# Bias by accumulating transfers, a joint Newton pass, and a re-ordered hand-over into the expert loop of an attention + MoE layer

## The chip, the cores and the metric

The kernel runs on one core of a Trainium2 chip. The metric is the device time of one execution in microseconds. Each kernel is timed in several runs and the median is given.

## The reference, cut to what matters

`x` has 8 × 512 tokens of 256 numbers. The layer is

```
x = x + attention(layernorm(x))        # ends with: out @ ow.T + ob
x = x + ffn(layernorm(x))
```

Attention works on the first 16 tokens of each batch only (`eff = min(ctx, HEAD) = 16`), in three iterations with a convergence test. For all other tokens its output before the last projection is zero, so there `x` only gains the row `ob`. These other tokens are 31 of the 32 tiles of 128 tokens. The ffn is a mixture of experts: a router (sigmoid of a 256 × 32 product, plus a bias) picks 4 of 32 experts per token (2 of 4 groups first), each expert is a gated MLP of width 128, and a shared MLP of width 256 is added for every token. All of it is float32.

## The kernel before, in words

Tokens are handled in 32 tiles of 128. Tile 0 holds the attention tokens. Tiles 1 to 31 come in five groups, `GROUPS_OF_TILES` (L50): (1,5), (5,9), (9,17), (17,25), (25,32). A tile's way:

1. **Statistics** (DVE, `statistic`, L1543). The bias `ob` is added to `x_sb` (`add_bias`, L1277), then `bn_stats` and `bn_aggr` (`moments`, L1284), then 1/sqrt. For groups 0 to 2 GpSimd takes the root (`inverse_root`, L692). For groups 3 and 4 DVE does it by itself (`newton`, L1300, 11 small instructions in a chain). The last instruction counts `norm_ready` up by one per group.
2. **Normalise, turn, route** (ACT `T`, PE `T`, ACT `L`, PE `L`; L798, L955, L812, L975). ACT waits for `norm_ready` of the group at its first tile, writes the normalised tile, PE transposes it, ACT keeps it, PE makes the router logits. From the 17th tile on, PE waits before each transpose until ACT has kept the last one.
3. **Shared MLP** (PE `G`, `U`, `D`; ACT `G`, `D`; DVE `U`, `A`).
4. **Stage and move** (ACT `S`, L829; GpSimd `move`, L743). ACT writes a tile four times, with the pair's number behind each row, and GpSimd scatters the four copies by indirect DMA to the rows of their experts in `slots_dram`. Move `n` handles tile `n+1`; move 31 handles tile 0. There are 32 moves of 4 transfers.
5. **Expert loop** (`u` = 0 to 136). SP loads 128 rows of one expert (`load_tile`, L588), PE transposes them (`turn_x`, L1175, two tiles ahead), multiplies by gate and up weights (L1192) and, one tile later, by the down weights (L1205). ACT copies the result to one of a ring of buffers (`keep_y`, L915, which waits for the scatter that last used that buffer), and GpSimd scatters it to `pairs_dram` (`scatter`, L762). Late in the loop SP also loads finished rows back (`load_rows`, L609) and DVE adds them up (L1816).

Attention itself is interleaved with 1 to 4. Its 23 steps pass from PE to DVE (or ACT) and back. What each engine does between two steps stands in hand-written tables, `FILL_PE`, `FILL_ACT` and `FILL_DVE` (L156 to L235); each engine executes its own table strictly in order. In `FILL_DVE`, `N0` to `N2` are bias, moments and Newton of group 3, `N3` to `N5` those of group 4, `N6` the shift of group 2, `R` pieces of the routing, `U` the shared MLP's product.

The places around the change:

- `place_of` (L75) gives the buffer of loop tile `u`. For `u` below `FIRST_LAPS` (L72) it uses 8 places, afterwards 16. Tiles 24 to 31 are the first to use places 8 to 15, which until then are the source of moves 24 to 30. `load_tile` therefore waits for them in full: `if not before_in_place(u): sp.wait_ge(moved[r], 16 * len(MOVED[r // TOPK]))` (L597). A tile whose place was used before waits for that tile's transpose, and for u - 16 at or above `KEPT` = 63 also for its scatter's landing (L596).
- `SOON` (L138) says how many scatters of the loop GpSimd does ahead of the last moves: `for u in range(SOON.get(n - 1, 0), SOON.get(n, 0)): scatter(u)` ahead of `move(n)` (L774). GpSimd is in order, so each scatter there puts the last moves off. SP waits for move 31 ahead of load 32 (`EARLY` = 32, L633).
- At `u` = 79, 84, 90 and 96 (`LOAD_AT`, L134) SP also issues two `load_rows`, behind the load of that tile.

Of the kernel before, what the change touches and what calls it, by code (L numbers as in the profile page):

```python
# [25 lines left out]
ALU = mybir.AluOpType  # L26
# [3 lines left out]
P = 128  # L30
BATCH, CTX, D = 8, 512, 256
# [3 lines left out]
TT = TOKENS // P  # L35
# [14 lines left out]
GROUPS_OF_TILES = [(1, 5), (5, 9), (9, 17), (17, 25), (25, 32)]  # L50
# [17 lines left out]
RING = MOVES * TOPK  # L68
NARROW = 24


FIRST_LAPS = RING + RING // 2  # L72


def place_of(u):  # L75

    return u % (RING // 2) if u < FIRST_LAPS else u % RING

# [40 lines left out]
def outs_used(k, n):  # L119
# [15 lines left out]
assert STAGES[:2] == [PARTS[0][1] - 1, PARTS[1][1] - 1] and STAGES[3] == BEFORE_END and DONE_BY[3] < FIXED  # L135
assert all(at - RING + 1 >= DONE_BY[[2 * pair + 2 <= t for t in STAGES].index(True)] for pair, at in enumerate(LOAD_AT))
assert SUM_AT[-1] + TOPK <= FIXED and LOAD_AT[-1] < FIXED
SOON = {TT - 3: 4, TT - 2: 9, TT - 1: 14}  # L138
RANK_STEP = 2
STAGE_IN_LOOP = {0: 25, 2: 26, 5: 27, 8: 28, 11: 29, 15: 30, 18: 31}  # L140
ADD_IN_LOOP = {1: 12, 7: 13, 13: 14, 17: 15}
# [67 lines left out]
]  # L209
FILL_DVE = [  # L210
    "R0 R0 N6 R0 R0 R0 R0 P0 P1 P2 R0 R0 N0 U0 N1 N2 U1",
    "N3 N4 N5 R1 R1 R1",
    "R1 R1 R1 U2 U3",
    "R1",
    "U4 R1",
# [64 lines left out]
def build_program(nc, x, qkvo, gate_up, down, sh_gate_up, sh_down, router, rows, cols, local, out,  # L280
                  tokens_dram, pairs_dram):
    ctx = ExitStack()
    with ctx:
        def sb(name, shape, dt=F32):
            return ctx.enter_context(nc.sbuf_tensor(name, shape, dt))

        def sem(name):
            return ctx.enter_context(nc.semaphore(name))
# [8 lines left out]
        x_sb = sb("x_sb", [P, TT, D])  # L297
# [21 lines left out]
        rstd = sb("rstd", [P, TT])  # L319
# [14 lines left out]
        def row(name):  # L334
            a, n = ROW_AT[name]
            return row_sb[:, a:a + n]
# [84 lines left out]

        att_x_in = sem("att_x_in")
        x_in = [sem(f"x_in{g}") for g in range(len(GROUPS_OF_TILES))]
        ob_in = sem("ob_in")
        router_in = sem("router_in")
        small_in = sem("small_in")
# [11 lines left out]
        norm_ready = sem("norm_ready")  # L438
# [238 lines left out]
        def _(pool):  # L677
# [14 lines left out]
            def inverse_root(what):  # L692

                rstds[0] += 1
                pool.wait_ge(var_ready, rstds[0])
                a, b = (0, 1) if what == 1 else what
                pool.tensor_tensor(rstd[:, a:b], var_e[:, a:b], half[:, a:b], ALU.pow).then_inc(rstd_ready, 1)
# [40 lines left out]
            assert made[0] == N_CONSTS  # L738
            for what in ROOTS[3:]:
                inverse_root(what)  # L740


            def move(n):  # L743
# [18 lines left out]
            def scatter(u):  # L762
                pool.wait_ge(y_ready, u + 1)
                if u < KEPT:
                    pool.wait_ge(ids_kept, u + 1)
                pool.indirect_dma_start(out=pairs_dram,  # L766
                                        out_offset=bass.IndirectOffsetOnAxis(
                                            ap=(kept_ids[:, u:u + 1] if u < KEPT else
                                                xg[:, place_of(u), D:ROW].bitcast(I32)), axis=0),
                                        in_=yb[out_of(u)], in_offset=None, bounds_check=PAIRS - 1,  # L770
                                        oob_is_err=False).then_inc(scattered[out_of(u)], 16)

            for n in range(TT):
                for u in range(SOON.get(n - 1, 0), SOON.get(n, 0)):  # L774
                    scatter(u)
                move(n)
            for u in range(SOON[TT - 1], FIXED):
                scatter(u)
# [472 lines left out]
        def _(dve):  # L1251
            done = [0]

            def seq(ins):

                done[0] += 1
                ins.then_inc(dve_seq, 1)
                dve.wait_ge(dve_seq, done[0])
# [18 lines left out]
            def add_bias(g):  # L1277

                a, b = GROUPS_OF_TILES[g]
                dve.wait_ge(x_in[g], 16)  # L1280
                seq(dve.tensor_tensor(x_sb[:, a:b, :], x_sb[:, a:b, :],
                                      row("ob").unsqueeze(1).to_broadcast([P, b - a, D]), ALU.add))
# [259 lines left out]

            def statistic(k):  # L1543

                a, b = GROUPS_OF_TILES[3 + k // 3 % 2]
                if k in (0, 3):
                    add_bias(3 + k // 3)
                elif k in (1, 4):
                    moments(3 + k // 3)
                elif k == 6:  # L1550
                    shifts(*GROUPS_OF_TILES[2])
                else:
                    seq(dve.tensor_scalar(var_e[:, a:b], mv[:, a:b, 1:2].rearrange("p t a -> p (t a)"), EPS, None, ALU.add))
                    newton(rstd[:, a:b], var_e[:, a:b], half_root[:, 0:b - a])
                    dve.scalar_tensor_tensor(shift[:, a:b], mv[:, a:b, 0:1].rearrange("p t a -> p (t a)"), -1.0,
                                             rstd[:, a:b], ALU.mult, ALU.mult).then_inc(norm_ready, 1)

            def prepare(k):

# [369 lines left out]
```

## Time and profile before

| | us |
|---|---|
| median of 3 runs (lowest, highest) | 442.76 (441.08, 446.77) |
| the profiled execution | 442.9 |
| its span on the core | 441.1 |
| PE busy | 363.4 (82%) |
| DVE busy | 303.3 (69%) |
| GpSimd (POOL) busy | 301.9 (68%) |
| ACT busy | 238.5 (54%) |

Read it as two halves. Up to about 180 us the engines prepare: statistics, routing, attention, shared MLP, moves. From there to about 411 us runs the expert loop, where PE is busy nearly all the time; then come the last sums and stores. An average over both hides what limits each: the busy shares of PE, DVE and POOL are close to one another. The views used below are the chain of work that ended last, the timelines of single engines (start in us, duration in us, line, operation, count, and in brackets the idle time before it and what ended it) and the list of transfers with the time to landing.

### The profile page before, as it was taken

The page shows a single profiled execution, that of the slowest core. Times are in us where ns is not written, and L with a number is a line of the kernel's source. Part 1 is how long each engine was busy: PE and PEld are TensorE (multiplying, and loading weights), DVE is VectorE, ACT ScalarE, POOL GpSimd, SP SyncE. Part 2 cuts the span into 40 slices and gives each one's busy share as a digit, 9 for nine tenths or more (in the row PEclk, how much of TensorE's full clock was granted, in tenths as well). Part 3 has the DMA queues.
Part 4 walks back from the last instruction along what each step waited for, and adds up shares of the span by engine and source line. Part 5 has one row for each costly group of instructions (what it writes and reads, how often), then busy time and mean ns, then how long its engine had stood idle before and what let it go on. Part 6 is the DMA issues. An engine that isn't in the chain of part 4 may idle for free.

```text
span 441.1 us, 9457 instructions
## 1 busy us (share of the span) xinstructions
PE 363.4 (82%) x2368; PEld 295.4 (67%) x2368; DVE 303.3 (69%) x1097; ACT 238.5 (54%) x612; POOL 301.9 (68%) x438
## 2 busy tenths in 40 slices
PE   0468899999788898799959999999999999999200
PEld 0354666757346455588849899999989989998200
DVE  3669995963997965367524468885477847887847
ACT  1454693578564656557725566556555656655100
POOL 5511888677887887877878777777777776666300
PEclk9999996999999999999989999999999999999855
DMA  7990233432228968778965885652798898997796
GB/s 168 250 332 24 90 115 115 155 119 92 111 103 330 397 243 273 266 234 274 291 200 170 274 241 152 186 173 97 255 308 282 293 328 278 340 292 250 264 309 214
DMA packets 47033, 98.01 MB, mean 222 GB/s; under 512 B 8697, under 2 KB 30846, under 8 KB 45696
## 3 DMA queue, kind: packets, MB, share of 16 engines
q1 hardware_dynamic: 33968, 62.70, 45.9%
q0 software_dynamic: 12720, 34.62, 21.1%
q8 instruction: 23, 0.38, 0.4%
q14 instruction: 34, 0.28, 0.2%
q10 hardware_dynamic: 288, 0.03, 0.1%
HBM read 53.93 MB, written 44.57 MB: 223 GB/s over the span
## 4 chain that ended last, share of the span: by engine, by line
PE 63%; DVE 15%; DMA 9%; issue 4%; ACT 3%; POOL 3%; SPq 1%; POOLq 0%; DVEq 0%; ACTq 0%
PE two_banks L1192 24%; PE two_banks L1205 12%; PE two_banks L1016 7%; PE two_banks L1179 6%; PE two_banks L1067 5%; DMA loopb<-slots_dram 3%; PE two_banks L971 3%; DVE x_sb L1816 3%; DMA slots_dram<-loopb,slot_i 2%; PE two_banks L965 2%; DMA gu_w<-pairs_dram 1%; DMA pairs_dram<-routing,loopb 1%; POOL pairs_dram L766 1%; PE two_banks L1151 1%; DVE loopb L1599 1%
## 5 line engine op out<-in xcount | busy, mean ns | idle before, releaser
L756 POOL DMA_INDIRECT slots_dram<-loopb,slot_i x128 | 129.0, 1008 | 49.3 <-issue 25.4
L1192 PE MATMUL two_banks<-routing,staged_w 128*128 128x128 f32 x1096 | 145.8, 276 | 0.1
L1192 PEld LDWEIGHTS two_banks<-routing,staged_w 128*128 128x128 f32 x1096 | 134.1, 193 | 0.4 <-ACT routing L908 0.4
L1205 PE MATMUL two_banks<-dn_w,routing 128*128 x274 | 83.3, 386 | 1.5 <-DVE routing L1802 1.3
L1802 DVE TENSOR_TENSOR routing<-routing,two_banks 128x128 f32<-128x128 f32 x137 | 39.1, 286 | 65.6 <-ACT routing L913 59.2
L1842 DVE COPY staged_w<-gu_w 128x512 f32 x137 | 62.2, 455 | 15.7 <-issue 12.4
L913 ACT ACTIVATE routing<-two_banks 128x128 f32<-128x128 f32 x137 | 38.0, 277 | 57.6 <-PE two_banks L1192 57.5
L1016 PE MATMUL two_banks<-gu_w,sgu_w 128*128 128x512 f32 (+1 forms) x128 | 63.1, 624 | 3.1 <-DVE loopb L1599 2.3
L1179 PE MATMUL two_banks<-ident,loopb 128*128 128x128 f32 x274 | 52.9, 275 | 10.3 <-DMA loopb<-slots_dram 8.9
L908 ACT ACTIVATE routing<-two_banks 128x256 f32<-128x256 f32 x137 | 52.0, 380 | 13.3 <-PE two_banks L1179 13.3
L766 POOL DMA_INDIRECT pairs_dram<-routing,loopb x44 | 45.7, 1038 | 17.4 <-issue 15.3
L1179 PEld LDWEIGHTS two_banks<-ident,loopb 128*128 128x128 f32 x274 | 38.0, 142 | 26.0 <-DMA loopb<-slots_dram 10.7
L1205 PEld LDWEIGHTS two_banks<-dn_w,routing 128*128 128x128 f32 x274 | 41.8, 193 | 3.4 <-issue 3.0
L766 POOL DMA_INDIRECT pairs_dram<-routing,stats x33 | 35.0, 1059 | 9.7 <-issue 7.3
L841 ACT ACTIVATE loopb<-x_sb,shift,rstd 128x1024 f32<-128x1024 f32 x32 | 39.5, 1234 | 2.8 <-DMA slots_dram<-loopb,slot_i 2.7
L1016 PEld LDWEIGHTS two_banks<-gu_w,sgu_w 128*128 128x128 f32 x128 | 24.0, 203 | 25.2 <-issue 18.4
L923 ACT ACTIVATE routing<-two_banks 128x256 f32<-128x256 f32 x77 | 29.6, 384 | 13.9 <-PE two_banks L1205 13.9
L965 PE MATMUL two_banks<-ident,gu_w 128*128 128x128 f32 x62 | 14.8, 337 | 22.2 <-POOL gu_w L736 15.9
L1067 PE MATMUL two_banks<-sdn_w,loopb 128*128 128x256 f32 x124 | 30.2, 386 | 3.2 <-ACT gu_w L880 1.3
L965 PEld LDWEIGHTS two_banks<-ident,gu_w 128*128 128x128 f32 x62 | 9.8, 183 | 28.5 <-POOL gu_w L736 15.8
L1067 PEld LDWEIGHTS two_banks<-sdn_w,loopb 128*128 128x128 f32 x124 | 22.6, 190 | 8.5 <-issue 3.5
L766 POOL DMA_INDIRECT pairs_dram<-sgu_w,loopb x20 | 20.0, 999 | 8.2 <-issue 7.5
(302 smaller groups left out, 514.6 us busy)
## 6 DMA issues: line engine op xcount, KB each, us to landing
loopb<-slots_dram SPq DMA_DIRECT2D x137, 128.5 KB, 2.8
routing<-pairs_dram SPq DMA_DIRECT2D x14, 512.0 KB, 5.3
loopb<-pairs_dram SPq DMA_DIRECT2D x10, 512.0 KB, 4.4
slots_dram<-blank SPq DMA_DIRECT2D x33, 136.0 KB, 27.1
gu_w<-in_gate_up SPq DMA_DIRECT2D x2, 2048.0 KB, 10.7
gu_w<-pairs_dram SPq DMA_DIRECT2D x8, 512.0 KB, 7.8
gu_w<-in_gate_up SPq DMA_DIRECT2D x6, 512.0 KB
x_sb<-in_x SPq DMA_DIRECT2D x2, 1024.0 KB, 13.9
```

Of the source, the lines that this page charges most:

```text
L756: pool.indirect_dma_start(out=slots_dram, out_offset=bass.IndirectOffsetOnAxis(ap=slot_i[:, at:at + 1], axis=0), in_=xg[:, r, :] if n < TT ...
L766: pool.indirect_dma_start(out=pairs_dram, out_offset=bass.IndirectOffsetOnAxis(ap=(kept_ids[:, u:u + 1] if u < KEPT else xg[:, place_of(u) ...
L841: act.activation(rows_of[:, :, 0:D], x_sb[:, t, :].unsqueeze(1).to_broadcast([P, TOPK, D]), ACT.Identity, bias=shift[:, t:t + 1], scale=rs ...
L908: act.activation(xT[:, u % 2], turn_ps[u % 2], ACT.Copy).then_inc(xT_ready, 1)
L913: act.activation(silu[:, u % 2, 0:I], bank[2 + u % 2][:, 0:I], ACT.Silu).then_inc(silu_done, 1)
L1016: ins = pe.matmul(o[:, 0:n], weights[:, m, c, :], xnT[:, 4 * q:4 * q + n // P, c, :], start=(c == 0), stop=(c == KC - 1))
L1067: ins = pe.matmul(pair_y_ps[:, i, :], pair_hid[:, m, t:t + P], sdn_w[:, m, :], start=(m == 0), stop=(m == 1))
L1179: ins = pe.transpose(turn_ps[u % 2][:, c, :], xg[:, place_of(u), c * P:(c + 1) * P], ident[:, :])
L1192: ins = pe.matmul(bank[2 + u % 2][:, m * P:(m + 1) * P], staged_w[:, u % 2, c, m * I:(m + 1) * I], xT[:, u % 2, c, :], start=(c == 0), sto ...
L1205: ins = pe.matmul(y_ps(u), hid[:, u % 2, 0:P], w, start=True, stop=True)
L1802: dve.tensor_tensor(hid[:, u % 2, 0:I], silu[:, u % 2, 0:I], bank[2 + u % 2][:, I:2 * I], ALU.mult).then_inc(hid_ready, 1)
L1842: dve.tensor_copy(staged_w[:, u % 2].rearrange("p c i -> p (c i)"), gu_w[:, bass.ds(ids[first][u % EIDS], 1)].rearrange("p a c i -> p (a c ...
```

## The change

Six edits in three places:

- `FIRST_LAPS` goes from 24 to 32. Tiles 24 to 31 use the first 8 places once more.
- `SOON` goes from 4, 9, 14 to 2, 5, 8. Eight scatters instead of 14 stand ahead of move 31 (2, 3 and 3 ahead of moves 29, 30, 31).
- The bias of groups 3 and 4 is added by two accumulating transfers that GpSimd issues after its roots, and `add_bias` is not called for these groups. DVE waits for each before `bn_stats`.
- One Newton pass takes both groups together, and `norm_ready` goes up by 2 behind it. `N4` (moments of group 4) moves ahead of the first wait for attention, `N5` (the joint pass) stays behind it.
- `Z0` and `Z1`, two dummy ACT instructions that ask for the Silu table, go.
- In `FILL_ACT`, `L20` goes ahead of `S5`.

```
-FIRST_LAPS = RING + RING // 2
+FIRST_LAPS = 2 * RING
-SOON = {TT - 3: 4, TT - 2: 9, TT - 1: 14}
+SOON = {TT - 3: 2, TT - 2: 5, TT - 1: 8}
 FILL_ACT:
-    "L14 G1 L15 T16 T17 L16 T18 L17 Z0 C1 G2 L18 D0 T19 S4 T20 T21 T22 L19 D1 S5 L20 Z1 L21 L22 T23 G3 L23 T24 "
+    "L14 G1 L15 T16 T17 L16 T18 L17 C1 G2 L18 D0 T19 S4 T20 T21 T22 L19 D1 L20 S5 L21 L22 T23 G3 L23 T24 "
 FILL_DVE:
-    "R0 R0 N6 R0 R0 R0 R0 P0 P1 P2 R0 R0 N0 U0 N1 N2 U1",
-    "N3 N4 N5 R1 R1 R1",
+    "R0 R0 N6 R0 R0 R0 R0 P0 P1 P2 R0 R0 U0 N1 U1 N4",
+    "N5 R1 R1 R1",
 @block.gpsimd, behind the last inverse_root:
+            for g, (a, b) in list(enumerate(GROUPS_OF_TILES))[3:]:
+                pool.wait_ge(ob_in, 16)
+                pool.wait_ge(x_in[g], 16)
+                pool.dma_start(x_sb[:, a:b, :], row("ob").unsqueeze(1).to_broadcast([P, b - a, D]), accum_op=ALU.add
+                               ).then_inc(bias_added[g - 3], 16)
 statistic(k):
-                a, b = GROUPS_OF_TILES[3 + k // 3 % 2]
-                if k in (0, 3):
-                    add_bias(3 + k // 3)
-                elif k in (1, 4):
+                a, b = GROUPS_OF_TILES[3][0], TT
+                if k in (1, 4):
+                    dve.wait_ge(bias_added[k // 3], 16)
                     moments(3 + k // 3)
 ...
                     dve.scalar_tensor_tensor(shift[:, a:b], mv[:, a:b, 0:1].rearrange("p t a -> p (t a)"), -1.0,
-                                             rstd[:, a:b], ALU.mult, ALU.mult).then_inc(norm_ready, 1)
+                                             rstd[:, a:b], ALU.mult, ALU.mult).then_inc(norm_ready, 2)
```

## Rows read from the trace of the kernel before

**Rows 1.** The page: the chain that ended last, shares of the span by engine.

```profile
PE 63%; DVE 15%; DMA 9%; issue 4%; ACT 3%; POOL 3%; SPq 1%; POOLq 0%; DVEq 0%; ACTq 0%
```

**Rows 2.** Timeline of PE in the loop: start us, duration us, then [idle before <-releaser].

```profile
228.60 0.69 PE L1179 MATMUL two_banks<-ident,loopb 128*128 128x128 f32 x2 [5.49 <-DMA loopb<-slots_dram]
229.08 1.92 PE L1192 MATMUL two_banks<-routing,staged_w 128*128 128x128 f32 x8
...
243.76 0.44 PE L1179 MATMUL two_banks<-ident,loopb 128*128 128x128 f32 x2 [1.09 <-DMA loopb<-slots_dram]
244.04 1.06 PE L1192 MATMUL two_banks<-routing,staged_w 128*128 128x128 f32 x8
...
324.45 1.06 PE L1192 MATMUL two_banks<-routing,staged_w 128*128 128x128 f32 x8
...
326.80 0.44 PE L1179 MATMUL two_banks<-ident,loopb 128*128 128x128 f32 x2 [0.86 <-DMA loopb<-slots_dram]
```

**Rows 3.** The chain in order of time, ahead of the stall: start us, us, what.

```profile
223.37 2.43 DMA slots_dram<-loopb,slot_i
...
226.28 2.28 DMA loopb<-slots_dram
```

**Rows 4.** Timeline of POOL: moves (L756) and scatters (L766).

```profile
238.69 0.96 POOL L756 DMA_INDIRECT slots_dram<-loopb,slot_i  x1
...
239.95 1.10 POOL L766 DMA_INDIRECT pairs_dram<-loopb,stats  x1 [0.19 <-DVE stats L1862]
...
307.26 0.98 POOL L766 DMA_INDIRECT pairs_dram<-routing,loopb  x1 [0.30 <-issue]
...
360.12 1.03 POOL L766 DMA_INDIRECT pairs_dram<-sdn_w,loopb  x1 [0.87 <-ACT sdn_w L923]
```

**Rows 5.** Timeline of SP's queue: tile loads (L599), merged.

```profile
249.53 60.71 SPq L599 DMA_DIRECT2D loopb<-slots_dram  x36
...
312.39 6.80 SPq L599 DMA_DIRECT2D loopb<-slots_dram  x5
...
321.29 6.71 SPq L599 DMA_DIRECT2D loopb<-slots_dram  x6
```

**Rows 6.** Transfers issued from 280 to 340 us: count, then median us to landing.

```profile
loopb<-slots_dram SPq DMA_DIRECT2D x30, 128.5 KB, 2.7
...
pairs_dram<-routing,loopb POOLq DMA_INDIRECT x15, 6.0
pairs_dram<-routing,stats POOLq DMA_INDIRECT x9, 2.5
```

**Rows 7.** Timeline of DVE, 41 to 60 us.

```profile
41.55 2.28 DVE L1281 TENSOR_TENSOR x_sb<-x_sb,row_sb 128x2048 f32<-128x2048 f32 x1
...
50.63 0.68 DVE L1599 TENSOR_TENSOR loopb<-loopb,two_banks 128x512 f32<-128x512 f32 x1
...
51.83 2.01 DVE L1281 TENSOR_TENSOR x_sb<-x_sb,row_sb 128x1792 f32<-128x1792 f32 x1
53.88 2.39 DVE L1288 BATCH_NORM_STATS2 stats<-x_sb 128x6 f32<-128x256 f32 x7
...
56.91 0.27 DVE L1553 TENSOR_SCALAR var_e<-mv 128x7 f32<-128x7 f32 x1
...
59.42 0.17 DVE L1555 SCALAR_TENSOR_TENSOR shift<-mv,rstd 128x7 f32<-128x7 f32 x1
```

**Rows 8.** Timeline of ACT, 48 to 51 us.

```profile
48.17 0.59 ACT L876 ACTIVATE loopb<-two_banks 128x512 f32<-128x512 f32 x1
...
50.75 1.09 ACT L809 ACTIVATE gu_w<-x_sb,shift,rstd 128x256 f32<-128x256 f32 x2 [1.43 <-DVE shift L1555]
```

**Rows 9.** Timeline of PE before the loop.

```profile
31.64 0.69 PE L965 MATMUL two_banks<-ident,gu_w 128*128 128x128 f32 x2 [3.81 <-ACT gu_w L809]
32.12 3.62 PE L1016 MATMUL two_banks<-gu_w,sgu_w 128*128 128x512 f32 x4
...
51.37 1.99 PE L1067 MATMUL two_banks<-sdn_w,loopb 128*128 128x256 f32 x8 [0.32 <-DVE loopb L1599]
53.20 0.38 PE L965 MATMUL two_banks<-ident,gu_w 128*128 128x128 f32 x2
```

**Rows 10.** Timeline of POOL: its wait for the first slots.

```profile
41.95 2.99 POOL L756 DMA_INDIRECT slots_dram<-loopb,slot_i  x1 [14.73 <-DVE slot_i L1392]
```

**Rows 11.** Transfers issued from 7.0 to 7.4 us: us to landing.

```profile
x_sb<-in_x SPq DMA_DIRECT2D x1, 896.0 KB, 22.7
```

More of the change, by code:

```diff
@@ L423, in build_program @@
         x_in = [sem(f"x_in{g}") for g in range(len(GROUPS_OF_TILES))]
+        bias_added = [sem(f"bias_added{g}") for g in (3, 4)]
         ob_in = sem("ob_in")
```

## The prediction

> **What bounds the kernel now.** I read the chain of work that ended last first. It lies mostly on PE [rows 1], so what counts is what holds PE up. Then I read PE's timeline through the loop for idle brackets. There is one large one, 5.49 us ahead of tile 24's transpose, and the matmuls right after it take 1.92 us where they take 1.06 us elsewhere: the array came back at its half clock [rows 2]. The chain says why. POOL issues the last transfer's group of move 30, it lands 2.43 us later, and only then does SP load tile 24, which takes 2.28 us more [rows 3]. At tile 32 comes a second, small wait of 1.09 us, behind move 31 [rows 2]. From there PE needs (324.45 - 244.04)/52 = 1.546 us per tile (tiles 31 to 83) without a stop. The third place is tile 85, 0.86 us.
>
> POOL's timeline shows what these waits hang on. From scatter 14, at 239.95, to scatter 63, at 307.26, it needs 1.37 us each, with never more than 0.3 us between two: it is behind PE and works off a queue. The first real idle bracket is 0.87 us, at 360.12 [rows 4]. PE is the bound, and POOL follows closely behind as the second. Where do they touch? Load u waits for the landing of scatter u - 16 from u = 79 on. The 36 loads that end at 310.24 are 44 to 79 [rows 5], so load 79 leaves at about 309.9. That is scatter 63's 307.26 plus its landing of 2.5 us [rows 4, 6], while PE transposed tile 63 some 17 us earlier. So from load 79 on SP runs at POOL's pace, not at PE's.
>
> **Part 1, tiles 24 to 31 in the first places, fewer scatters ahead of the last moves.** Load 24 now waits only for tile 16's transpose, long done, so the 5.49 us and the slow restart go. What is late next is load 32, which still needs move 31. Six scatters fewer stand ahead of it, each 0.98 + 0.30 = 1.28 us of POOL [rows 4], so its last transfer leaves at 238.69 - 7.7 = 231.0. From there to tile 32's transpose took 243.76 - 238.69 = 5.07 us [rows 2, 4], which gives 236.1. PE, without the stop, would be there at 228.60 - 5.49 + 8 x 1.546 = 235.5. So it waits 0.6 us and is **7.7 us ahead** of before at tile 32.
>
> Does it stay ahead? POOL does the same scatters and moves in another order, so scatter 14 and all after it keep their times (239.95, 307.26). Loads 79 and on keep theirs too. PE would want tile 79's transpose at 324.45 - 5 x 1.546 - 0.2 - 7.7 = 308.8, but load 79 leaves at 309.9 and lands 2.7 us later [rows 5, 6], at 312.6: the first 3.8 us are given back. Loads 80 to 84 leave from 312.4 to 319 [rows 5], bound by scatters that by now take 6.0 us to land [rows 6]. Load 85 leaves at 321.29, behind four loads of finished rows, and tile 85's transpose was at 326.80 because of it, already with PE waiting [rows 2, 5]. None of this hangs on PE. So at tile 85 PE is where it was, and from there on it is bound by its own pace to the end. **Net of part 1: 0.** The bounds are -7.7 (nothing given back) and +1.5: the gains come back as idle brackets of 3 us and more ahead of tiles 79 and 85, and a restart at half clock there costs, like the one at 229.08, 0.86 us in the eight gate and up matmuls and about as much in the rest of the tile [rows 2]. I take 0, since both fixed times above stand in the rows.
>
> **Part 2, statistics of groups 3 and 4.** DVE loses two bias adds (2.28 and 2.01 us) and one Newton pass, 59.42 - 56.91 + 0.2 = 2.7 us [rows 7]: 7.0 us of DVE work. But its order decides. Before, U1 stood behind bias, moments and Newton of group 3, at 50.63. Without the bias and the Newton pass DVE reaches it at 50.63 - 2.3 - 2.7 = 45.6. But U1 needs ACT's Silu, 48.17 + 0.59 = 48.8 [rows 8], which does not hang on DVE: U1 runs at 48.85, and 3.2 us of the saving is idle time. Behind it come the moments of group 4 and the copy for attention, then the joint pass. U1 and the copy took 51.83 - 50.63 = 1.20 us, moments to the start of the shift 59.42 - 53.88 = 5.54 us [rows 7]; 15 columns in place of 7 change nothing that such small instructions would show. The shift starts at 48.85 + 1.20 + 5.54 = 55.6.
>
> ACT waits for exactly this before it normalises the first tile of group 3. It started at 50.75 [rows 8] and now starts about 55.8, 5.0 us later, and stands in order behind that wait with everything else, the staging for POOL too. PE's transpose of that tile ran at 53.20, as it had waited for U1 and the product behind it (51.37) [rows 9]. Now it can run at 55.8 + 0.6 = 56.4: **3.2 us later**. Behind it on PE stand gate and up of the shared MLP and then attention's projections, so attention moves as well. DVE's own gain (group 1's routing 3.9 us earlier) does not help, as its next attention step waits for PE.
>
> PE idles some 3.4 us ahead of that transpose. After 3.81 us of idle time four gate matmuls took 3.62 us, about twice their later time [rows 9]: the array was at 1.2 GHz. I take 1.6 us for the restart, between nothing and the 1.8 us of that row, near its upper end as the idle times are alike. The Trainium skill (TensorE: Matmul & The Clock Gate, the table on matmul throughput) warns against idle gaps between bursts of matmuls, since the array falls back to half rate; by it the restart is charged, without it part 2 costs 3.2. The rows at 31.64 and 228.60 agree.
>
> Part 2 thus puts off everything behind it, POOL's start on the last part of the slots as well, by **+4.8 us**. I find no waiting on anything fixed in time before the loop that could absorb it. Bounds: 0, if a later half-clock phase of PE goes away in exchange, and +8 with a second one.
>
> **The accumulating transfers.** The trace has none. POOL is free from about 27.2 to 41.95 [rows 10]. The last group of x lands at 7.1 + 22.7 = 29.8 [rows 11]. An indirect transfer of 128 rows costs POOL 0.96 us [rows 4]; at that price per row, 1024 and 896 rows are 7.7 and 6.7 us, which ends at 41.7 to 42, just in time for the first move; at the low end they cost 1 us each. Landing: from 2.5 us (a scatter) to 22.7 us (the last load of x, in a crowd). DVE needs group 3 at about 42.3 and group 4 at 49.5. I take landing within 8 us of the issue, near the small end, since no other transfer runs then: nothing is paid, and for group 3 the 3.2 us ahead of U1 cover a late one. For group 4 there is no cover: each us beyond 49.5 is a us of the total.
>
> **The small edits.** Z0 and Z1 are 0.2 us each on ACT, beside waits. L20 ahead of S5 saves ACT's 1.4 us only if tile 20 is turned by then; before it had just been. Both 0.
>
> **The sum.** The profiled execution took 442.9 us (median of the runs 442.76, the same within 0.2): 442.9 + 0 + 4.8 = 447.7, **448 us**.
>
> **Rivals.**
> - *Late bias* (slower). The second accumulating transfer lands after 49.5 and N4 waits; ACT's normalising, PE and attention stand behind. It decides once landing takes over 8 us after a POOL issue that ends at 41.7. With two thirds of the 22.7 us it lands 7 to 8 us late: 456. Against it: the DMA engines are empty then. By the Trainium skill (DMA: Bandwidth & Descriptors, Anatomy of one DMA) a transfer from POOL takes about 2.0 us + bytes/436 GB/s, an estimate of 4.4 us, by which this rival would not occur; no row shows an accumulating one. 0.15.
> - *The head start stays.* SP's loads from 79 on turn out not to be tied to POOL, or POOL catches up sooner: 447.7 - 7.7 = 440. Against it stand load 79's time and POOL's gapless queue. 0.12.
> - *The prelude absorbs the delay* (a half-clock phase goes away, or ACT's wait is hidden): 443. 0.17.
> - *The stall at tile 24 is merely moved within tiles 24 to 32*: then too tile 85 decides, 448. 0.04.
> - The forecast, 444 to 452: 0.52.
>
> **Numbers.** 2% is 8.9 us, about what a measurement of this kernel can tell from no change: 434 and 451.6. Faster needs the head start kept and the prelude neutral at once (435) and a bit more: 0.05. Slower is the late bias and the upper end of the forecast: 0.18. The rest, 0.77, is within. The range from 438 to 455 takes in the kept head start and part of the late bias.
>
> **What would show it.** Right: no bracket at tile 24; tile 32's transpose 7 to 8 us sooner after the loop's start; new brackets of 2 to 4 us at tiles 79 and 85, and tile 85 as long after the loop's start as before; ACT's first tile of group 3 at 55 to 56 us; the loop starting 3 to 7 us later. Wrong: a bracket of DVE ahead of the moments of group 4, load 79 leaving earlier against the loop's start, or a loop that starts no later.

## The result, and the profile after

| | before | after |
|---|---|---|
| median | 443.0 us (4 runs) | 449.76 us (4 runs, 449.0 to 450.77) |
| the profiled execution | 442.9 | 449.0 |
| its span | 441.1 | 447.2 |
| granted clock of TensorE, mean | 0.960 | 0.943 |

The ratio is 1.0143, with an interval of 1.0073 to 1.0214: slower by more than the noise, while the interval leaves open whether by 2%. The forecast was 448. Ratios, here and below, are against the kernel before on the same chip and leave out runs more than 1.5% above a kernel's fastest, on one chip 19 of 35 runs of the kernel before, so that the four ratios taken there (medians 443.82, 438.29, 438.30 and 437.47) can be up to 0.3% too high.

The gate and up product of each loop tile is taken up by one DVE instruction (L1802 before, L1807 after), 137 of them. I read their starts off DVE's timeline; they serve as mileposts. After minus before, in us:

| milepost | before | after | difference | what happens since the last one |
|---|---|---|---|---|
| tile 0 | 182.37 | 188.68 | +6.3 | prelude |
| tile 22 | 223.03 | 230.45 | +7.4 | first loop tiles at half clock |
| tile 32 | 246.99 | 247.25 | +0.3 | the stall at tile 24 is gone: -7.2 |
| tile 84 | 328.48 | 337.99 | +9.5 | given back at 79 and 80: +9.3 |
| tile 136 | 410.37 | 419.11 | +8.7 | |
| end of the span | 441.1 | 447.2 | +6.1 | last sums, -2.6 |

**The prelude.** ACT's timeline in the kernel after; the wait is the last bracket:

```profile
48.50 0.60 ACT L882 ACTIVATE loopb<-two_banks 128x512 f32<-128x512 f32 x1
...
56.22 1.09 ACT L815 ACTIVATE gu_w<-x_sb,shift,rstd 128x256 f32<-128x256 f32 x2 [6.57 <-DVE shift L1560]
```

Before, the same normalising began at 50.75 after 1.43 us of waiting [rows 8]. DVE and PE after:

```profile
42.12 0.69 DVE L1604 TENSOR_TENSOR loopb<-loopb,two_banks 128x512 f32<-128x512 f32 x1 [0.51 <-PE two_banks L1022]
42.72 2.70 DVE L1294 BATCH_NORM_STATS2 stats<-x_sb 128x6 f32<-128x256 f32 x8
...
49.19 0.69 DVE L1604 TENSOR_TENSOR loopb<-loopb,two_banks 128x512 f32<-128x512 f32 x1 [3.08 <-ACT loopb L882]
49.79 2.38 DVE L1294 BATCH_NORM_STATS2 stats<-x_sb 128x6 f32<-128x256 f32 x7
...
56.01 0.17 DVE L1560 SCALAR_TENSOR_TENSOR shift<-mv,rstd 128x15 f32<-128x15 f32 x1
```

```profile
56.87 0.44 PE L971 MATMUL two_banks<-ident,gu_w 128*128 128x128 f32 x2 [3.68 <-ACT gu_w L815]
```

DVE did less work [rows 7] and delivered later: the shift of group 3, which ACT waits for, now comes out of one chain with group 4's, behind U1 (49.19), which waits 3.08 us for ACT's Silu. PE's transpose is at 56.87 instead of 53.20 [rows 9].

**The accumulating transfers**, in POOL's timeline, and then in the list of transfers issued from 27 to 32 us (the last number is the median time to landing in us):

```profile
27.12 1.82 POOL L745 DMA_DIRECT2D x_sb<-row_sb  x1
30.35 1.74 POOL L745 DMA_DIRECT2D x_sb<-row_sb  x1 [1.41 <-DMA x_sb<-in_x]
41.90 1.14 POOL L762 DMA_INDIRECT slots_dram<-loopb,slot_i  x1 [9.82 <-DVE slot_i L1398]
```

```profile
x_sb<-row_sb POOLq DMA_DIRECT2D x1, 1024.0 KB, 14.0
x_sb<-row_sb POOLq DMA_DIRECT2D x1, 896.0 KB, 15.4
```

The issue costs POOL 1.8 us each, inside a wait of 14.7 us it had anyway [rows 10]. The data is there at 27.12 + 14.0 = 41.1 and 30.35 + 15.4 = 45.8. DVE reads it at 42.72 and 49.79, and neither `bn_stats` row above has a bracket.

**The loop.** PE's timeline after:

```profile
185.06 0.69 PE L1185 MATMUL two_banks<-ident,loopb 128*128 128x128 f32 x2 [2.65 <-DMA loopb<-slots_dram]
...
186.41 1.91 PE L1198 MATMUL two_banks<-routing,staged_w 128*128 128x128 f32 x8
...
233.20 0.44 PE L1185 MATMUL two_banks<-ident,loopb 128*128 128x128 f32 x2 [0.72 <-DMA loopb<-slots_dram]
...
320.19 0.44 PE L1185 MATMUL two_banks<-ident,loopb 128*128 128x128 f32 x2 [2.94 <-DMA loopb<-slots_dram]
...
326.00 0.69 PE L1185 MATMUL two_banks<-ident,loopb 128*128 128x128 f32 x2 [3.42 <-DMA loopb<-slots_dram]
326.48 1.91 PE L1198 MATMUL two_banks<-routing,staged_w 128*128 128x128 f32 x8
329.47 1.91 PE L1198 MATMUL two_banks<-routing,staged_w 128*128 128x128 f32 x8
```

The brackets of 5.49 at tile 24 and 1.09 at tile 32 [rows 2] are gone (0.72 at tile 25 is what is left). New ones stand ahead of tiles 79 (2.94) and 80 (3.42). Behind the second, the eight gate and up matmuls took 1.91 us in each of two tiles where 1.06 is normal [rows 2]: the array had fallen to 1.2 GHz. SP's queue and POOL's timeline say what tiles 79 and 80 waited for:

```profile
229.95 88.40 SPq L600 DMA_DIRECT2D loopb<-slots_dram  x55
319.08 0.81 SPq L621 DMA_DIRECT2D loopb<-pairs_dram  x2
320.48 6.89 SPq L600 DMA_DIRECT2D loopb<-slots_dram  x5
```

```profile
213.54 1.00 POOL L772 DMA_INDIRECT pairs_dram<-routing,stats  x1 [0.19 <-issue]
...
247.55 1.24 POOL L772 DMA_INDIRECT pairs_dram<-loopb,stats  x1 [0.30 <-issue]
...
315.35 1.02 POOL L772 DMA_INDIRECT pairs_dram<-routing,loopb  x1 [0.30 <-issue]
```

The 55 loads that end at 318.35 are tiles 25 to 79. Scatter 14 left at 247.55 (before 239.95), scatter 63 at 315.35 (before 307.26) [rows 4]: POOL is 7.6 and 8.1 us later than before. PE had lost only 0.3 us by tile 32, ran into POOL's schedule and took over its delay. The five loads from 80 to 84 take 6.89 us, the same 1.4 us each as before [rows 5], and the chain of waits says how long tile 80's took to land (start us, us, what):

```profile
320.48 5.48 DMA loopb<-slots_dram
```

**The end.** PE's last instruction is 8.7 us later, the span 6.1. The missing 2.6 us lie in the last transfers of rows, which landed faster in this execution; the rows are of before, then of after:

```profile
gu_w<-pairs_dram SPq DMA_DIRECT2D x8, 512.0 KB, 7.8
```

```profile
gu_w<-pairs_dram SPq DMA_DIRECT2D x8, 512.0 KB, 6.4
```

Over all fourteen profiles this landing is 6.4 to 8.5 us, whatever the kernel, and the stretch from the start of PE's last product to the end goes from 27.7 to 32.1 us (30.3 before, 27.7 after). I count it as scatter between executions.

### The profile page after: what moved, and what is told of

Read it like the earlier page. It is cut to its first block, busy times and chain, and to the rows that moved or that the text cites. A ratio compares the mean times of both kernels' runs of the same rounds, so it can differ in the third digit from the quotient of the medians.

```text
span 447.2 us, 9446 instructions
## 1 busy us (share of the span) xinstructions
PE 367.7 (82%) x2368; PEld 298.2 (67%) x2368; DVE 297.7 (67%) x1082; ACT 238.5 (53%) x610; POOL 305.4 (68%) x440
## 4 chain that ended last, share of the span: by engine, by line
PE 61%; DVE 13%; DMA 6%; issue 6%; SPq 4%; POOL 4%; ACT 4%; DVEq 0%; POOLq 0%; ACTq 0%
PE two_banks L1198 22%; PE two_banks L1211 11%; PE two_banks L1022 8%; PE two_banks L1185 6%; PE two_banks L1073 4%; DMA loopb<-slots_dram 3%; PE two_banks L977 3%; POOL pairs_dram L772 3%; DVE x_sb L1821 3%; SPq L577 2%; PE two_banks L971 2%; DMA pairs_dram<-routing,loopb 2%; SPq L600 1%; DMA gu_w<-pairs_dram 1%; PE two_banks L1157 1%
## 5 line engine op out<-in xcount | busy, mean ns | idle before, releaser
L1198 PE MATMUL two_banks<-routing,staged_w 128*128 128x128 f32 x1096 | 148.5, 280 | 0.1
L1198 PEld LDWEIGHTS two_banks<-routing,staged_w 128*128 128x128 f32 x1096 | 136.8, 196 | 0.3 <-ACT routing L914 0.3
L1807 DVE TENSOR_TENSOR routing<-routing,two_banks 128x128 f32<-128x128 f32 x137 | 39.2, 286 | 70.4 <-ACT routing L919 63.6
L1211 PE MATMUL two_banks<-dn_w,routing 128*128 x274 | 84.2, 389 | 1.3 <-DVE routing L1807 1.2
L1022 PE MATMUL two_banks<-gu_w,sgu_w 128*128 128x512 f32 (+1 forms) x128 | 64.1, 633 | 3.0 <-DVE loopb L1604 2.2
L1185 PE MATMUL two_banks<-ident,loopb 128*128 128x128 f32 x274 | 54.3, 281 | 10.7 <-DMA loopb<-slots_dram 10.1
L815 ACT ACTIVATE gu_w<-x_sb,shift,rstd 128x256 f32<-128x256 f32 x31 | 17.4, 592 | 18.7 <-DVE shift L1280 12.2
```

The lines of the kernel that those rows point to most:

```text
L1022: ins = pe.matmul(o[:, 0:n], weights[:, m, c, :], xnT[:, 4 * q:4 * q + n // P, c, :], start=(c == 0), stop=(c == KC - 1))
L1185: ins = pe.transpose(turn_ps[u % 2][:, c, :], xg[:, place_of(u), c * P:(c + 1) * P], ident[:, :])
L1198: ins = pe.matmul(bank[2 + u % 2][:, m * P:(m + 1) * P], staged_w[:, u % 2, c, m * I:(m + 1) * I], xT[:, u % 2, c, :], start=(c == 0), sto ...
L1211: ins = pe.matmul(y_ps(u), hid[:, u % 2, 0:P], w, start=True, stop=True)
L1807: dve.tensor_tensor(hid[:, u % 2, 0:I], silu[:, u % 2, 0:I], bank[2 + u % 2][:, I:2 * I], ALU.mult).then_inc(hid_ready, 1)
```

## The experiments

Theory at the outset: part 1 (buffers and move order) gains 7 to 8 us at tile 32 and all of it is given back around 79 to 85, since loads from 79 on are tied to POOL's scatters; part 2's joint Newton pass makes ACT and PE late in the prelude and that arrives at the end; the transfers cost nothing. Main rivals: the head start is lost to something else; the accumulating transfers are the cost.

The table holds DVE's mileposts of the profiled executions, each against the kernel before. "Loop" is tile 22, the last one ahead of the stall.

| kernel | median us | ratio (interval) | loop | tile 32 | tile 84 | tile 136 |
|---|---|---|---|---|---|---|
| part 1 alone | 443.05 | 0.9984 (0.9928 to 1.0040) | -1.4 | -9.2 | -0.7 | -1.1 |
| part 2 alone | 447.54 | 1.0133 (1.0062 to 1.0204) | +5.1 | +6.4 | +5.6 | +5.2 |
| transfers, two passes | 442.13 | 1.0009 (0.9976 to 1.0042) | +1.5 | +1.9 | +2.9 | +1.7 |
| after + kept numbers | 445.65 | 1.0066 (1.0026 to 1.0105) | +6.9 | -1.1 | +4.2 | +4.4 |
| part 1 + kept numbers | 438.29 | 0.9960 (0.9912 to 1.0008) | -0.7 | -7.4 | -3.6 | -3.7 |
| + row loads later | 438.30 | 0.9927 (0.9880 to 0.9974) | -0.3 | -8.0 | -8.7 | -5.6 |
| + transfers | 437.47 | 0.9919 (0.9872 to 0.9966) | +2.5 | -4.8 | -5.5 | -2.4 |
| + store later | **435.13** | **0.9821 (0.9778 to 0.9863)** | -2.0 | -10.0 | -10.3 | -9.2 |
| that, joint pass | 442.21 | 1.0014 (0.9971 to 1.0056) | +5.9 | -2.2 | -2.7 | -1.5 |
| that, without part 1 | 442.37 | 1.0004 (0.9975 to 1.0034) | +1.1 | +1.4 | +0.3 | +1.8 |
| `FIRST_LAPS` alone | 443.82 | 1.0065 (1.0009 to 1.0120) | +1.2 | +3.2 | +2.4 | +2.1 |
| `SOON` alone | 443.69 | 1.0010 (0.9970 to 1.0051) | -2.3 | -9.0 | +0.7 | -0.2 |

### Part 1 alone

```
 kernel before, with
-FIRST_LAPS = RING + RING // 2
+FIRST_LAPS = 2 * RING
-SOON = {TT - 3: 4, TT - 2: 9, TT - 1: 14}
+SOON = {TT - 3: 2, TT - 2: 5, TT - 1: 8}
```

> The kernel before with part 1 alone (FIRST_LAPS 32 and SOON 2, 5, 8). My theory (the head start is given back to POOL): PE is 7 to 8 us ahead at tile 32 and level with before or up to 1.5 us late from tile 85 on, so 443 us, between 441 and 445; scatter 63 leaves when it did before. Rival (the head start is real and only the statistics cost it): 435 to 437 us, with no idle bracket of PE over 1 us ahead of tiles 79 to 85.

PE's timeline, brackets between 220 and 330 us:

```profile
223.79 0.44 PE L1179 MATMUL two_banks<-ident,loopb 128*128 128x128 f32 x2 [0.42 <-DMA loopb<-slots_dram]
...
310.72 0.44 PE L1179 MATMUL two_banks<-ident,loopb 128*128 128x128 f32 x2 [2.91 <-DMA loopb<-slots_dram]
...
315.93 0.69 PE L1179 MATMUL two_banks<-ident,loopb 128*128 128x128 f32 x2 [3.05 <-DMA loopb<-slots_dram]
...
326.10 0.44 PE L1179 MATMUL two_banks<-ident,loopb 128*128 128x128 f32 x2 [0.88 <-DMA loopb<-slots_dram]
```

Gained from loop to tile 32: 9.2 - 1.4 = 7.8 us. Given back by tile 84: 8.5 us. No difference in the time. The new brackets (tiles 79 and 80) add up to 6.0 us; the one at tile 85 stood there before (0.86) [rows 2]. The rest I put down to the slower matmuls behind them, without having isolated it. Scatter 63 left at 305.90 against 307.26, that is 1.4 us earlier, just like the loop's start: against the loop's own clock it left when it did before.

### Part 2 alone

```
 kernel after, with
-FIRST_LAPS = 2 * RING
+FIRST_LAPS = RING + RING // 2
-SOON = {TT - 3: 2, TT - 2: 5, TT - 1: 8}
+SOON = {TT - 3: 4, TT - 2: 9, TT - 1: 14}
```

> The changed kernel with part 1 undone (FIRST_LAPS 24, SOON 4, 9, 14): statistics, transfers and the small ACT edits stay. My theory (all of the slowdown is the later release of group 3's first tile): the loop starts 5 to 6 us later than before and the time is 448 to 450 us, the same as with both parts. Rival (the two parts need each other, or part 1 costs something too): 443 to 445 us, with the loop starting within 2 us of before.

ACT's timeline:

```profile
56.23 1.09 ACT L815 ACTIVATE gu_w<-x_sb,shift,rstd 128x256 f32<-128x256 f32 x2 [6.66 <-DVE shift L1560]
```

The stall at tile 24 is back (6.39 us), nothing is lost from 79 to 85, and the time is 1.3% above before: 447.5 where I had expected 448 to 450. By the ratios (1.0133 and 1.0143) that is nearly the whole loss of the change.

### The transfers with two Newton passes

```
 kernel after, with FILL_ACT, FIRST_LAPS and SOON of before, statistic(k) again one group at a time
 (norm_ready up by 1 each), still without add_bias, and
-    "R0 R0 N6 R0 R0 R0 R0 P0 P1 P2 R0 R0 N0 U0 N1 N2 U1",
-    "N3 N4 N5 R1 R1 R1",
+    "R0 R0 N6 R0 R0 R0 R0 P0 P1 P2 R0 R0 U0 N1 N2 U1",
+    "N4 N5 R1 R1 R1",
 (against before)
```

> The kernel before with the bias of groups 3 and 4 by the two accumulating transfers, but with its own order and two Newton passes (moments and Newton of group 3, then U1, then those of group 4 behind the first attention step). My theory (the transfers cost nothing, the joint pass is what delays): ACT starts group 3 at 48.7 to 49.5 us, PE's transpose of its first tile runs at 52 to 53 us, the loop starts as before or up to 2 us earlier, 441 to 443 us. Rival (the transfers themselves cost: they take DMA or SBUF time from others): 446 us or more, with the loop starting later although group 3 is released early.

ACT's timeline, the tile that waited until 56.2 with the joint pass:

```profile
49.60 1.08 ACT L815 ACTIVATE gu_w<-x_sb,shift,rstd 128x256 f32<-128x256 f32 x2
```

No bracket, and 1.15 us sooner than before [rows 8]. The time is that of before, within 0.4%. So neither the transfers nor their waits cost anything. Nor do they gain: 4.3 us of DVE work [rows 7] went, but PE's transpose of that tile ran at 53.08 against 53.20 [rows 9], since it waits for U1 as before. The loop's start is 1.5 us later than before, where I had expected it up to 2 us earlier; that is within the spread between executions described at the end.

The loss of part 2 is thus what this kernel lacks: the joint pass, with the small ACT edits that came with it. No run separates these two, but the traces do for the larger part: ACT's wait of 6.6 us for the shift stands ahead of all of these edits in ACT's order, so PE's later transpose is the joint pass alone.

### After, with the pair numbers of all fixed tiles kept

Load `u` waits for scatter `u` - 16 from 79 on because the buffer also holds the pairs' numbers, which the scatter reads. Here DVE keeps a copy for all 137 tiles, not for 63, and this wait goes.

```
+IDS_KEPT = FIXED
-                    if v < KEPT:
+                    if v < IDS_KEPT:
 (the same in scatter and where DVE copies the numbers)
```

> The changed kernel with one thing more: DVE copies the pair numbers of all 137 fixed tiles aside (before: of the first 63), so that no tile load of the fixed part waits for a scatter's landing. SP still waits for scatters 0 to 62 ahead of the first loads of finished rows at tile 79. My theory (load 79 and on run at POOL's pace): load 79 leaves some us earlier, PE still stops once, ahead of tile 80, for about 4 us, and not again at tiles 81 to 85; PE gains 3 to 5 us there against the changed kernel, 445 to 447 us. Rival (the brackets come from the DMA engines, crowded by the loads of finished rows): the same brackets and 449 to 451 us.

SP's queue and PE's one remaining bracket in the loop:

```profile
314.12 0.82 SPq L622 DMA_DIRECT2D loopb<-pairs_dram  x2
315.53 3.39 SPq L601 DMA_DIRECT2D loopb<-slots_dram  x5
318.97 1.15 SPq L622 DMA_DIRECT2D routing<-pairs_dram  x2
320.36 3.77 SPq L601 DMA_DIRECT2D loopb<-slots_dram  x6
```

```profile
320.76 0.69 PE L1186 MATMUL two_banks<-ident,loopb 128*128 128x128 f32 x2 [3.67 <-DMA loopb<-slots_dram]
```

The time is 445.65, within the 445 to 447 expected. The loads come 0.68 us apart instead of 1.4, and from tile 32 to 84 5.3 us are lost instead of 9.3. What holds up tile 80 now is the other wait on scatters at this place: the two loads of finished rows at `LOAD_AT` 79 read what scatters 0 to 62 wrote, and the loads of 80 and on queue behind them.

### Part 1 with the numbers kept

```
 kernel before + part 1 + IDS_KEPT = FIXED
```

> The kernel before, with the early laps and the early moves (FIRST_LAPS 32, SOON 2, 5, 8), and VectorE keeps the pair numbers of all 137 fixed tiles, so that SyncE's loads from tile 79 on have no scatter to wait for; the bias stays on VectorE. My theory (the head start of 7 to 8 us at tile 32 is lost because the loads from 79 on follow GpSimd's scatters one by one, and because the rows of the first token tiles are asked for at place 79, behind scatter 62): the first cause goes, the second stays. Loads from 79 on come under 0.8 us apart instead of 1.4, tile 84 starts about 2 us sooner than in the kernel before by the same clock, and the time is 439 to 442. Rival 1 (the issue of the loads was not it: TensorE loses the head start to the scatters anyway, through the buffers of outputs): loads under 0.8 us apart, tile 84 no sooner, 443. Rival 2 (the ids were the only tie): the head start stays whole, 435 to 436.

One bracket over 1 us (2.98 at tile 80), tile 84 3.6 us sooner than before where I had expected about 2. My theory gave 439 to 442; 438.3 is a little below. The interval of the ratio still touches 1.

### Row loads five places later

```
-SUM_AT = [81, 86, 91, 96, 108, 113, 118, 123, 128, 133]
+SUM_AT = [86, 91, 96, 101, 108, 113, 118, 123, 128, 133]
-LOAD_AT = [79, 84, 90, 96, 110, 116, 121, 126, 131, 135]
+LOAD_AT = [84, 89, 94, 99, 110, 116, 121, 126, 131, 135]
```

> As the one before it, and the first four pairs of row loads are asked for five places later (84, 89, 94, 99 instead of 79, 84, 90, 96) and summed five tiles later. By my theory the wait for scatter 62 is then over before SyncE comes to it: no bracket of more than 1 us around tiles 79 to 86, tile 84 starts 6 to 8 us sooner than in the kernel before, and the time is 435 to 438. Rival 1 (GpSimd's scatters run without a gap and are 5 us behind TensorE at tile 104 already; 8 us more of it come back as a wait further on, at the second or third pair, or behind the last tile, where the last scatters are waited for): 440 to 443, with a new bracket after tile 89 or a longer stretch behind the last tile. Rival 2 (the later sums of the rows come to lie behind the loop's end): 443 or more.

```profile
361.50 0.44 PE L1180 MATMUL two_banks<-ident,loopb 128*128 128x128 f32 x2 [1.80 <-DMA loopb<-slots_dram]
```

The head start gets past tile 84 whole (-8.7), and the bracket at 79 to 86 is gone. But the median is only 438.3, the same as without the edit: 2.7 us go between tiles 104 and 110, at this bracket, ahead of tile 111. SP's first store of the output stands right behind load 110 and waits for the eighth sum, which I had made later. Rival 1 had allowed for a new bracket after tile 89, but behind POOL's scatters; a third wait on SP's own queue I had not listed. The next but one experiment tests it. Behind the loop this execution was also unlucky, 32.1 us against 30.3.

### The same with the transfers

```
 the last kernel + the transfers and FILL_DVE of "transfers, two passes"
```

> As the one before it, and the bias of the last two groups comes by the two accumulating transfers, with VectorE's two Newton passes in their old order. The transfers alone made no difference (442.1 against 442.0), so my theory gives the time of the one before it to 1 us: 435 to 438. Rival (two operations on VectorE are saved ahead of the last stats, and the loop starts sooner): 1 to 2 us below the one before it.

437.5 against 438.3 on the same chip: no difference to speak of, as expected.

### The store four places later

```
-                if u == LOAD_AT[4]:
+                if u == LOAD_AT[4] + 4:
                     sp.wait_ge(tile_summed, 8)
                     store(*OUT_GROUPS[0])
```

> The last version (early laps and moves, kept pair numbers, the first row loads and sums five places later, transfers for the bias with two Newton passes), and SyncE's first store of the output stands at tile 114 instead of tile 110. In that version SyncE waits for the eighth sum in front of the store (issued at 352.7 us in the variant without the transfers), the loads behind it are late and TensorE waits 1.2 to 1.8 us for the rows of its next tiles; 2 to 3 us of the head start go between tiles 104 and 110. My theory: with the store four places later this bracket goes, tile 110 keeps what tile 104 has, and the time is 434 to 436. Rival (the loads are late there because GpSimd's scatters, without a gap until 398 us, release the buffers late, or the end is set by the last scatters): the bracket stays or moves and the time is that of the last version, 437 to 438.

A summary of stretches, the line of 312 to 340 us in the kernel after, then in this one (after the length: busy us and count of PE, PEld, DVE, ACT, POOL, then granted clock, DMA share, GB/s):

```profile
312.00:340.00 28.00, 21.64 (x141) 19.33 (x140) 10.97 (x32) 11.32 (x36) 21.61 (x22) 0.82 0.76 249
```

```profile
312.00:340.00 28.00, 28.00 (x214) 25.75 (x214) 20.87 (x75) 16.80 (x54) 21.66 (x21) 1.00 0.79 270
```

PE is busy for 28.00 of 28 us at full clock, where it lost 6.4 us and part of its clock before. From tile 104 to 110 0.7 us are lost instead of 2.1 (2.7 without the transfers), and the largest bracket left on PE is 0.81 us. **435.1 us, 1.8% below before by the ratio and 3.3% below after by the medians, which come from different series**: the version that beats both.

### That version with the joint pass, and without part 1

```
 joint: statistic(k), FILL_DVE and FILL_ACT of the kernel after
 without part 1: FIRST_LAPS and SOON of the kernel before
```

> The fastest version (early laps and moves, kept pair numbers, row loads and sums five places later, store at tile 114, transfers for the bias), but with the statistics of the changed kernel: one joint Newton pass, ACT waits for it at its first tile of group 3. This prices part 2 where nothing further on is tied to GpSimd's scatters. My theory: the loop starts 5 to 6 us later than with two passes and the whole of it arrives at the end: 440 to 442. Rival (part of the 6 us of the changed kernel came from the tie to GpSimd, as the 3.7 us between loop start and tile 84 suggest, or the loop's start varies by itself): 437 to 439.

> The fastest version without the early laps and moves (FIRST_LAPS 24, SOON 4, 9, 14 as in the kernel before). This prices part 1 where its gain has nothing to give it back to. My theory: the bracket of 5 to 6 us at tile 24 and the one of 1 to 2 us at tile 32 are back, and all of that arrives at the end: 441 to 443. Rival (the gain lies in the later places alone, and the stall at tile 24 is hidden further on): 435 to 437.

Each costs 7 us: 442.2 and 442.4 against 435.1, with ratios to before of 1.0014 and 1.0004 against 0.9821. The mileposts show the joint pass as +7.9 at the loop's start (5.9 + 2.0) and the missing part 1 as +8.3 between loop and tile 32 (gain of 8.0 against a loss of 0.3). Both arrive at the end nearly whole. The first is 2 us more than the 5 to 6 expected for the loop's start; in the second the bracket at tile 24 is back (5.44 us), but none at tile 32, where I had expected 1 to 2. The version without part 1 has all the later edits and is still no faster than before, so these edits alone gain nothing. Part 1 is worth 7 us once the three waits further on are out of the way, and 0 while they stand.

### One constant alone

```
 kernel before with FIRST_LAPS = 2 * RING      (first)
 kernel before with SOON = 2, 5, 8             (second)
```

> The kernel before with FIRST_LAPS 32 alone; the last three moves stay at scatters 4, 9 and 14. My theory: the wait at tile 24 for the moves is no longer in front of the load of tile 24 but stands at the load of tile 32, so the bracket at tile 24 goes and one of 4 to 6 us appears at tile 32 or just behind it; what is gained is 1 to 3 us at tile 32 and is given back at 79 to 85. Time 441 to 444, no difference. Rival (each of the two constants carries half of the gain): no bracket over 2 us at tile 32, head start 4 us or more there.

> The kernel before with the last three moves at scatters 2, 5 and 8 alone (FIRST_LAPS stays 24). My theory: the load of tile 24 still waits for the last move, but that is issued some 7 to 9 us sooner, so the bracket of 5.6 us at tile 24 shrinks to under 1.5 us, none appears at tile 32, and tile 32 starts 4 to 8 us sooner than before by the same clock; tiles 79 to 86 show brackets of 2 to 3 us, and the time is 441 to 444, no difference. Rival (both constants are needed for the head start, as the change has them together): a bracket of over 3 us at tile 24 stays.

PE's bracket of the first, then of the second:

```profile
245.14 0.69 PE L1179 MATMUL two_banks<-ident,loopb 128*128 128x128 f32 x2 [8.30 <-DMA loopb<-slots_dram]
```

```profile
222.07 0.44 PE L1179 MATMUL two_banks<-ident,loopb 128*128 128x128 f32 x2 [1.27 <-DMA loopb<-slots_dram]
```

With `FIRST_LAPS` alone both old waits (5.49 + 1.09) are one of 8.30 at tile 32: no head start, and no difference in the time to speak of (medians 443.82 and 443.07). I had expected 4 to 6 us there and a small gain. But tile 32 hangs on move 31, which had not moved, and so it takes in the stall of tile 24 whole. With `SOON` alone tile 32 is 6.7 us ahead of its loop start's difference (9.0 - 2.3), and brackets of 1.11 and 3.83 us at tiles 79 and 80 take it back. Nearly all of part 1's gain is the order of the moves.

## Why the prediction was right

**Joint pass.** Predicted: U1 at 48.85, the shift at 55.6, ACT at about 55.8, PE's transpose at 56.4. Measured: 49.19, 56.01, 56.22, 56.87, each 0.3 to 0.5 us late, because ACT's Silu ended 0.3 us later than in the row I used. I had charged 4.8 us, 3.2 for this transpose and 1.6 for the restart at half clock. Both terms stand in PE's rows; these are of before, then of after:

```profile
54.39 1.88 PE L1016 MATMUL two_banks<-gu_w,sgu_w 128*128 128x512 f32 x4
...
66.27 1.08 PE L971 MATMUL two_banks<-rt_w,gu_w 128*128 128x32 f32 x8 [0.47 <-ACT gu_w L814]
```

```profile
58.12 3.38 PE L1022 MATMUL two_banks<-gu_w,sgu_w 128*128 128x512 f32 x4
...
72.17 1.08 PE L977 MATMUL two_banks<-rt_w,gu_w 128*128 128x32 f32 x8 [0.99 <-ACT gu_w L820]
```

The transpose is 3.7 us later. The four gate matmuls behind it take 1.5 us more, with a granted clock of 0.72 from 56 to 62 us where before had 1.00: the restart. A third cost I had put at nothing: the router matmuls wait 0.5 us more for ACT, which now stages a tile (`S5`) between keeping tiles 20 and 21; that is the edit that put `L20` ahead of `S5`. All three stand in each of the four profiles with the joint pass (3.2 to 4.1, 1.5 to 1.7 and 0.5 us) and in none of the ten without it. At the router matmuls PE is 5.9 us late (72.17 against 66.27).

From there to the loop the difference goes up and down with phases at half clock. The summary of 68 to 75 us, before and then after, gives the granted clock as the third number from the end:

```profile
68.00:75.00 7.00, 6.93 (x22) 4.87 (x22) 2.37 (x10) 3.20 (x7) 6.24 (x12) 0.52 0.32 117
```

```profile
68.00:75.00 7.00, 4.97 (x30) 3.28 (x29) 4.59 (x31) 4.11 (x9) 4.59 (x8) 1.00 0.22 80
```

This phase of before is gone in after, and PE is only 2.7 us late at 75 us. Another phase in after (granted clock 0.79 from 126 to 134 us) makes it 4.2. Then PE waits 2.65 us for its first rows of the loop where before had 1.50, and the first two tiles run their gate matmuls in 1.91 us each: 6.3 at tile 0, 7.4 at tile 22. Over all profiles, tile 22 lies at -2.3 to +2.5 against before in the ten kernels with two passes (that of before included; mean 0.0) and at +5.1 to +7.4 in the four with one (mean +6.4). The mechanism was right, the term 1.6 us too small by this mean and 2.6 us in the profile of after.

**Part 1.** Predicted 7.7 us ahead at tile 32: 7.2 in the kernel after, 7.8 alone. Predicted all of it given back, by brackets at tiles 79 and 85: given back it was, at 79 and 80. Tile 80's load is behind the two row loads and landed 5.5 us after its issue, not the 2.7 of [rows 6] that I used; at 85 part 1 alone had 0.9 us, as before, and the kernel after nothing. The cause (the tie to scatter `u` - 16 at POOL's pace) is shown by taking it away, but it carries the smaller part when taken away first. From the loop's start to tile 84 part 1 alone stands at +0.7 us, with the numbers kept at -2.9, with the row loads moved as well at -8.4: 3.6 us for the tie, 5.5 for the row loads at 79, which I had not counted. The Trainium skill (TensorE: Matmul & The Clock Gate, Why this matters for your kernels) has the array at half rate after idle gaps between bursts of matmuls; the two tiles at 1.91 us behind the bracket of 3.42 agree with it. Behind that of 2.94 the gate and up matmuls took 1.26 us.

**"Scatter 14 and all after it keep their times."** This step failed in size. Against the loop's own start (tile 22), scatter 14 is 0.2 us later in the kernel after (7.6 - 7.4) and 0.4 us later with part 1 alone (238.95 against 239.95, loop -1.4), small enough. But the prediction added the two parts as if they were independent: I took the prelude's delay as 4.8 at the end. POOL's delay was 8.1 us at scatter 63, and PE adopted it. Of the 9.3 us that went from tile 32 to 84, where 7.7 were predicted, 6.4 are the two brackets; the rest, with the 0.9 us that before lost at tile 85, is slower matmuls around them, 1.7 us of it in the two products at 1.91.

**The sum.** 447.7 was predicted for the profiled execution and 449.0 measured. The mechanism held, but that the total is off by only 1.3 us is partly luck. Taken at the mileposts, the terms were off by +2.6 (7.4 at tile 22, not 4.8), +0.5 (a gain of 7.2, not 7.7), +1.6 (9.3 given back, not 7.7), then -0.8 in the last 50 tiles and -2.6 behind the loop, which I had not priced. Together +1.3.

**Transfers.** Cost nothing, as predicted, but for other reasons. I had taken POOL's upper price (7.7 us of issue, landing within 8 us). Measured: 1.8 us of issue and 14 to 15.4 us to landing. Group 3 had 42.72 - 41.1 = 1.6 us to spare, group 4 4.0 us. I had also taken the DMA engines for empty at that time; in the trace before they are busy until about 34 us with other loads. The late bias (0.15) did not occur. A landing 1.6 us later would have made DVE wait for group 3, where the 3.08 us ahead of U1 would still have covered it.

**Rivals.** "The head start stays" needed the tie to POOL to be absent; it was there. "The prelude absorbs the delay" did not occur: the phase at 1.2 GHz that it counted on went and took back 3.2 us, and the phase at 130 us and the loop's first tiles cost as much again. "The stall is merely moved" is what `FIRST_LAPS` alone does.

## What to carry to other kernels

A gain in front of a queue that runs gapless is a loan: look for the next place where the faster engine waits for that queue, and count every wait there, not only the first; here three stood in a row on one queue (buffer release, row loads, store), and the gain arrived only when all three were out of the way. Merging two small passes saves instructions and costs the first consumer the wait for the second one's input; price it by who waits for the first result. And price terms one by one against mileposts: a total that is right to 1.3 us hid errors of 2.6 us with both signs.

## What the runs showed that I had not expected

- A POOL-issued transfer that adds 1 MB from one row of SBUF to SBUF took 14.0 us to land, one of 896 KB 15.4 us, while the issue took 1.8 us. By the Trainium skill (DMA: Bandwidth & Descriptors, Anatomy of one DMA) 1 MB from POOL takes about 4.4 us, an estimate; the measurement is three times that, and it decides here. The two transfers were in flight together from 30.4 to 41.1 us, beside other loads at first, so neither figure is the price of one alone.
- The first move of slots costs POOL 2.99 us where it is the first transfer that POOL issues [rows 10] and 1.14 us in the kernel after, where two came before it. So it is in all profiles: 2.99 us in the six kernels without the accumulating transfers, 1.14 in the eight with them. Where the 1.85 us go is not shown: the first accumulating transfer is hardly dearer than the second (1.82 against 1.74).
- The same prelude starts the loop at different times. The two kernels with later row loads and transfers differ only in one place at tile 110, and tile 22 is 4.5 us apart in their profiles (+2.5 and -2.0). One profile is thus no measure of an effect of 2 to 3 us; of the 2.3 us between these two medians (437.5 and 435.1, on different chips) I can only say that the removed bracket of 1.2 to 1.8 us points the same way.
